# Query stack in four transfers, maxima in pairs three groups ahead, and a new placing of the turn, in a fused attention and expert layer

### Which function is being tuned?

```python
x = x + ln(attention(ln(x)))
x = x + ln(experts(ln(x)))
# attention, for each element
q = rope(h @ Wq + bq); k = rope(h @ Wk + bk); v = h @ Wv + bv   # 16 heads, 4 groups
scores = where(causal, q @ k.T / 4, -inf)
out = softmax(scores) @ v
return out @ Wo + bo
# experts
gates = sigmoid(x @ gate_w + gate_b); top 2, divided by their sum
return x + mlp(x, shared) + sum(value * mlp(x, expert))
```

### Which lines change?

The load of the query stack is cut into four transfers by head groups, each with its own semaphore, and a group's maxima wait for the keys and their own quarter alone. The maxima run three groups ahead, so those of the next element begin in group 1; the maxima of two groups are split, transposed, copied and loaded as one pair, in buffers twice as wide. Nearly all places in MISC, MAX_AT and SIDE are new.

```diff
 MISC = {
-    (0, 8): [("mt", 1, 0)],
-    (1, 4): [("mt", 2, 0)],
-    (1, 6): [("qe", 0, 2)],
-    (1, 7): [("qe", 1, 2)],
-    (2, 1): [("mt", 3, 0)],
-    (2, 2): [("kk", 0, 2)],
-    (3, 2): [("ht", 0, -1), ("mt", 0, 1), ("ht", 1, -1)],
+    (1, 7): [("qe", 0, 2), ("qe", 1, 2)],
+    (1, 8): [("mt", 1, 0)],
+    (2, 8): [("kk", 0, 2)],
+    (3, 5): [("ht", 0, -1), ("ht", 1, -1)],
+    (3, 7): [("rg", 0, -1), ("mt", 0, 1)],
...
-MAX_AT = [[0, 2, 2, 5, 9, 10], [1, 2, 3, 4, 8, 9], [0, 1, 4, 5, 8, 9], [0, 1, 4, 6, 7, 10]]
-SUMS_AT = [10, 3]
+MAX_AT = [[0, 1, 3, 5, 9, 10], [0, 1, 4, 5, 8, 9], [0, 1, 2, 5, 8, 9], [0, 0, 4, 5, 7, 9]]
+SUMS_AT = [10, 5]
 SIDE = {
-    "load_stacks": (1, 7),
-    "load_x_res": (2, 0),
-    "load_x": (0, 6),
-    "store_q0": (2, 7),
+    "load_stacks": (0, 6),
+    "load_x_res": (1, 5),
+    "load_x": (1, 6),
+    "store_q0": (1, 10),
...
-    "norm_proj_a": (1, 7),
-    "norm_proj_b": (1, 7),
+    "norm_proj_a": (1, 9),
+    "norm_proj_b": (1, 9),
...
-                    order.append(((g, e), "M", ((g + 2) % G, u), 0 if g < 2 else 1))
+                    order.append(((g, e), "M", ((g + 3) % G, u), 0 if g < 1 else 1))
...
             def load_stacks(b):
                 sp.dma_start(ks[0:KR, b % 2], k_stack_dram[b % 2].rearrange("k d g t -> (k d) g t")) \
-                    .then_inc(stacks_loaded[b % 2], 16)
-                sp.dma_start(qs[0:KR, b % 2], q_stack_dram[b % 2].rearrange("k d h t -> (k d) h t")) \
-                    .then_inc(stacks_loaded[b % 2], 16)
+                    .then_inc(k_stack_loaded[b % 2], 16)
+                for g in range(G):
+                    heads = slice(g * HG, (g + 1) * HG)
+                    sp.dma_start(qs[0:KR, b % 2, heads], q_stack_dram[b % 2, :, :, heads].rearrange("k d h t -> (k d) h t")) \
+                        .then_inc(q_stack_loaded[b % 2][g], 16)
...
             def score_max(b, g, u):
-                if g == 0 and u == 0:
-                    pe.wait_ge(stacks_loaded[b % 2], PER_LOAD * (b // 2 + 1))
+                if u == 0:
+                    if g == 0:
+                        pe.wait_ge(k_stack_loaded[b % 2], 16 * (b // 2 + 1))
+                    pe.wait_ge(q_stack_loaded[b % 2][g], 16 * (b // 2 + 1))
...
             def score_exp(b, g, u):
-                if u == 0:
-                    pe.wait_ge(negmax_loaded[g % 2], 16 * (2 * b + g // 2 + 1))
+                if u == 0 and g % 2 == 0:
+                    pe.wait_ge(negmax_loaded[g // 2], 16 * (b + 1))
```

More of the change, by code:

```diff
@@ L65 @@
 MISC = {
[L66 to L69, removed]
-    (0, 8): [("mt", 1, 0)],
+    (0, 3): [("xt", 0, 2)],
+    (0, 6): [("xt", 1, 2)],
+    (0, 7): [("ot", 0, -1), ("ot", 1, -1)],
     (0, 9): [("cn", 0, -2), ("at", 0, -1), ("at", 1, -1)],
     (0, 10): [("op", 0, -1)],
-    (1, 3): [("op", 1, -1)],
-    (1, 4): [("mt", 2, 0)],
-    (1, 6): [("qe", 0, 2)],
-    (1, 7): [("qe", 1, 2)],
-    (2, 1): [("mt", 3, 0)],
-    (2, 2): [("kk", 0, 2)],
@@ L79 @@
-    (2, 4): [("vt", 0, 2)],
-    (3, 2): [("ht", 0, -1), ("mt", 0, 1), ("ht", 1, -1)],
-    (3, 3): [("rg", 0, -1)],
-    (3, 5): [("rt", 0, -1)],
-}
-MAX_AT = [[0, 2, 2, 5, 9, 10], [1, 2, 3, 4, 8, 9], [0, 1, 4, 5, 8, 9], [0, 1, 4, 6, 7, 10]]
-SUMS_AT = [10, 3]
+    (1, 1): [("op", 1, -1)],
+    (1, 7): [("qe", 0, 2), ("qe", 1, 2)],
[3 more added lines that the diff above has]
+    (3, 7): [("rg", 0, -1), ("mt", 0, 1)],
+    (3, 9): [("rt", 0, -1)],
@@ L88 @@
+    (3, 10): [("vt", 0, 2)],
+}
+MAX_AT = [[0, 1, 3, 5, 9, 10], [0, 1, 4, 5, 8, 9], [0, 1, 2, 5, 8, 9], [0, 0, 4, 5, 7, 9]]
+SUMS_AT = [10, 5]
 SIDE = {
-    "load_stacks": (1, 7),
-    "load_x_res": (2, 0),
-    "load_x": (0, 6),
-    "store_q0": (2, 7),
[L93 to L96, removed]
+    "load_stacks": (0, 6),
+    "load_x_res": (1, 5),
+    "load_x": (1, 6),
+    "store_q0": (1, 10),
+    "store_h2": (3, 9),
+    "store_q1": (2, 1),
+    "store_k": (3, 9),
+    "scatter0": (0, 9),
@@ L97 @@
     "scatter1": (1, 0),
     "scatter2": (1, 2),
[L99 to L107, removed]
-    "split1c": (3, 1),
-    "split2a": (3, 6),
-    "split2b": (3, 7),
-    "split2c": (3, 7),
-    "norm_proj_a": (1, 7),
-    "norm_proj_b": (1, 7),
-    "norm_2_a": (2, 10),
-    "norm_2_b": (2, 10),
-    "norm_1_a": (3, 10),
-    "norm_1_b": (3, 10),
@@ L118 @@
-    "weigh_choice_a": (0, 4),
-    "weigh_choice_b": (0, 5),
+    "scatter3": (1, 4),
+    "root_proj": (1, 3),
+    "root_2": (1, 10),
+    "root_1": (3, 8),
+    "split0a": (1, 3),
+    "split0b": (1, 5),
+    "split0c": (1, 7),
+    "split1a": (2, 3),
+    "split1b": (2, 5),
+    "split1c": (3, 1),
+    "split2a": (3, 9),
+    "split2b": (3, 9),
+    "split2c": (3, 9),
+    "norm_proj_a": (1, 9),
+    "norm_proj_b": (1, 9),
+    "norm_2_a": (2, 10),
+    "norm_2_b": (3, 2),
+    "norm_1_a": (3, 9),
@@ L120 @@
+    "norm_1_b": (3, 9),
+    "weigh_choice_a": (0, 3),
+    "weigh_choice_b": (0, 6),
     "plan_ends": (0, 9),
     "plan_tiles": (1, 0),
[L122 to L125, removed]
+    "plan_limits": (1, 1),
+    "stats_proj_a": (1, 1),
+    "stats_proj_b": (1, 4),
+    "moments_proj": (1, 6),
     "add_residual_a": (1, 9),
     "add_residual_b": (1, 9),
-    "stats_2_a": (1, 10),
+    "stats_2_a": (1, 9),
     "stats_2_b": (2, 1),
-    "moments_2": (2, 2),
@@ L131 @@
[L131 to L134, removed]
+    "moments_2": (2, 1),
+    "stats_1_a": (2, 7),
+    "stats_1_b": (3, 0),
+    "moments_1": (3, 0),
+    "choose": (3, 10),
 }
@@ L347, in attention_phase @@
         k_parts = k_parts_negmax_t[0:G * DH]
-        negmax_t = k_parts_negmax_t[G * DH:G * DH + PARTS * HG, 0:2]
+        negmax_t = k_parts_negmax_t[G * DH:G * DH + PARTS * 2 * HG, 0:2]
         qs = sb("qs", [P, 2, H, T], BF16)
@@ L351, in attention_phase @@
         va = sb("va", [P, 3, NT, G * 2 * DH])
[L352 to L355, removed]
+        negmax = sb("negmax", [P, 2, NT, 2 * HG])
+        negmax_rest = sb("negmax_rest", [P, NT, 2 * HG])
+        zero_heads = sb("zero_heads", [P, NT, 2 * HG])
+        negmax_parts = sb("negmax_parts", [P, 2, NT, PARTS, 2 * HG], BF16)
         probs = sb("probs", [P, PROBS_COLS])
@@ L406, in attention_phase @@
         parts_stored = [sem(f"parts_stored{k}") for k in range(2)]
-        stacks_loaded = [sem(f"stacks_loaded{k}") for k in range(2)]
+        k_stack_loaded = [sem(f"k_stack_loaded{k}") for k in range(2)]
+        q_stack_loaded = [[sem(f"q_stack_loaded{k}{g}") for g in range(G)] for k in range(2)]
         part_steps = sem("part_steps")
@@ L419, in attention_phase @@
         PER_STORE = 16 * 3 * PARTS
-        PER_LOAD = 16 * 2
         LN1, LN_PROJ, LN2 = range(3)
@@ L453, in store_parts @@
                 if unit == 0 and b >= 2:
-                    sp.wait_ge(stacks_loaded[b % 2], PER_LOAD * (b // 2))
+                    sp.wait_ge(k_stack_loaded[b % 2], 16 * (b // 2))
+                    for g in range(G):
+                        sp.wait_ge(q_stack_loaded[b % 2][g], 16 * (b // 2))
                 for part in range(PARTS):
@@ L472, in load_stacks, with load_negmax @@
                 sp.dma_start(ks[0:KR, b % 2], k_stack_dram[b % 2].rearrange("k d g t -> (k d) g t")) \
-                    .then_inc(stacks_loaded[b % 2], 16)
-                sp.dma_start(qs[0:KR, b % 2], q_stack_dram[b % 2].rearrange("k d h t -> (k d) h t")) \
-                    .then_inc(stacks_loaded[b % 2], 16)
[L477 to L481, removed]
+                    .then_inc(k_stack_loaded[b % 2], 16)
+                for g in range(G):
+                    heads = slice(g * HG, (g + 1) * HG)
+                    sp.dma_start(qs[0:KR, b % 2, heads], q_stack_dram[b % 2, :, :, heads].rearrange("k d h t -> (k d) h t")) \
+                        .then_inc(q_stack_loaded[b % 2][g], 16)
+            def load_negmax(b, pair):
+                sp.wait_ge(a_taken, A_NO["mt", pair, b] + 1)
+                sp.dma_start(qs[KR:KM, b % 2, 2 * HG * pair:2 * HG * (pair + 1), :], negmax_t[:, pair, :]) \
+                    .then_inc(negmax_loaded[pair], 16)
             def load_x(b):
@@ L593, in split, with split_max @@
                     steps.did(pool.tensor_tensor(r, roped_k[:, 0, :], roped_k[:, 1, :], ALU.add))
[L595 to L603, removed]
+            def split_max(b, pair):
+                group = 2 * b + pair
+                src = negmax[:, pair, :, :]
+                parts = [negmax_parts[:, pair, :, k, :] for k in range(PARTS)]
+                pool.wait_ge(d_taken, D_NO["M", (2 * pair + 1, NM - 1), b] + 1)
+                if b >= 1:
+                    pool.wait_ge(a_full, A_NO["mt", pair, b - 1] + 1)
                 steps = Steps(pool, part_steps, 4)
@@ L637, in root @@
                     pool.tensor_tensor(h2_std[:, b, :], var[:, :], out, ALU.mult)
-                    pool.tensor_tensor(h2_mean[:, b, :], moments[:, kind, :, 0], zero_heads[:, 0, :], ALU.add)
+                    pool.tensor_tensor(h2_mean[:, b, :], moments[:, kind, :, 0], zero_heads[:, 0, 0:NT], ALU.add)
```

(23 more changed lines are left out.)

### Where does the old version spend its time?

One profiled execution on the slowest core, in us unless ns is written; L12 is line 12 of the kernel. 1 busy time (PEld: TensorE's weight loads), 2 busy tenths in 40 slices (PEclk: granted clock), 3 DMA queues, 4 the chain that ended last, 5 costly groups with the idle time before them and its releaser, 6 DMA issues. The chain is left out here.

```text
span 2807.0 us, 61663 instructions
## 1 busy us (share of the span) xinstructions
PE 2496.9 (89%) x19054; PEld 1618.9 (58%) x19054; DVE 1937.4 (69%) x5205; ACT 1555.3 (55%) x3484; POOL 1687.5 (60%) x3032
## 2 busy tenths in 40 slices
PE   2899989999998999889989999998928999999997
PEld 1455555555555555555555555554516888888664
DVE  2667767767776776767767767775626777777787
ACT  1466555666555566655655666565613444444564
POOL 4445565665556566656665665554237777667787
PEclk7899998999999899999988999998959999999999
DMA  7233443343344334343443343343125655655897
GB/s 216 74 102 111 125 127 103 111 133 116 108 124 129 103 110 134 111 122 118 135 123 103 118 126 116 110 121 114 62 59 174 182 163 173 189 160 153 280 346 248
DMA packets 278098, 388.07 MB, mean 138 GB/s; under 512 B 26578, under 2 KB 236754, under 8 KB 274580
## 3 DMA queue, kind: packets, MB, share of 16 engines
q1 hardware_dynamic: 250228, 308.55, 37.6%
q0 software_dynamic: 27552, 75.57, 7.8%
HBM read 193.40 MB, written 172.27 MB: 130 GB/s over the span
## 5 line engine op out<-in xcount | busy, mean ns | idle before, releaser
L846 ACT ACTIVATE probs<-ps_a 128x512 f32<-128x512 f32 (+1 forms) x1408 | 740.0, 558 | 499.0 <-PE ps_a L731 490.9
L965 DVE TENSOR_REDUCE negmax<-ps_d 128x2 f32<-128x768 f32 (+3 forms) x768 | 781.1, 1039 | 260.4 <-PE ps_d L715 254.5
L713 PE MATMUL ps_d<-ks,qs 96*128 96x128 bf16 (+3 forms) x2048 | 513.9, 317 | 135.7 <-DMA qs<-q_stack_dram 127.3
L729 PE MATMUL ps_a<-qs,ks 99*128 99x512 bf16 (+3 forms) x2048 | 544.7, 310 | 13.2 <-DMA qs<-k_parts_negmax_t 8.1
L715 PE MATMUL ps_d<-mask_max,ident_bf 128*128 128x128 bf16 x2048 | 422.3, 232 | 0.0
L731 PE MATMUL ps_a<-mask_exp,ident_bf 128*128 128x128 bf16 x2048 | 397.3, 222 | 0.0
L713 PEld LDWEIGHTS ps_d<-ks,qs 96*128 96x128 bf16 x2048 | 212.8, 104 | 313.6 <-DMA qs<-q_stack_dram 138.4
L1333 POOL DMA_INDIRECT y_dram<-ysb,to_row x286 | 281.6, 985 | 116.1 <-POOL pool_cell L197 106.6
L743 PE MATMUL ps_out<-probs,va 128*32 128x512 f32 (+3 forms) x4096 | 329.9, 440 | 0.0
L1406 PE MATMUL ps_gu<-wgu,rows_t 128*128 x1144 | 298.7, 384 | 9.1 <-DVE rows_t L1559 8.9
L729 PEld LDWEIGHTS ps_a<-qs,ks 99*128 99x128 bf16 x2048 | 203.0, 99 | 179.7 <-issue 79.4
(11 more groups left out here) (191 smaller groups left out, 4860.9 us busy)
## 6 DMA issues: line engine op xcount, KB each, us to landing
qs<-q_stack_dram SPq DMA_DIRECT2D x32, 1536.0 KB, 10.8
rows<-sorted_dram SPq DMA_DIRECT2D x286, 129.0 KB
y_in<-y_dram SPq DMA_DIRECT2D x32, 1024.0 KB, 7.6
q_stack_dram<-q_parts SPq DMA_DIRECT2D x64, 384.0 KB, 3.6
x_in<-in_x SPq DMA_DIRECT2D x32, 512.0 KB, 4.2
q_stack_dram<-q_parts SPq DMA_DIRECT2D x64, 256.0 KB, 3.5
x<-in_x SPq DMA_DIRECT2D x32, 512.0 KB, 12.2
h_dram<-h SPq DMA_DIRECT2D x32, 512.0 KB, 2.9
```

The source lines that it names most:

```text
L713: pe.matmul(ps_d[:, number % 2, at:at + width], qs[0:KR, b % 2, h, j * P:(j + 1) * P], ks[0:KR, b % 2, g, 0:width], start=True, stop=False)
L729: pe.matmul(ps_a[:, number % 3, at:at + width], ks[0:KM, b % 2, g, j * P:(j + 1) * P], qs[0:KM, b % 2, g * HG + h0 + k, j * P:T], start=Tr ...
L846: act.activation(probs[:, at:at + nh * width], ps_a[:, number % 3, 0:nh * width], ACT.Exp) \
L965: dve.tensor_reduce(negmax[:, g % 2, j, h0:h0 + nh], src, AX_X, ALU.max, negate=True) \
```

### What were the times without the change?

| | before |
|---|---|
| median of 3 runs | 2,813.61 us |
| profiled execution, and its span | 2,809.15 us, 2,807.0 us |
| granted TensorE clock, mean | 0.926 |
| TensorE, weight loads | 2,496.9 us (89%), 1,618.9 us (58%) |
| VectorE, ScalarE, GpSimd | 1,937.4 us (69%), 1,555.3 us (55%), 1,687.5 us (60%) |
| load of the query stack | 32 times 1,536 KB, median 10.8 us from issue to landing |
| load of the residual rows `x` | 32 times 512 KB, median 12.2 us from issue to landing |

### Faster or slower?

New time over old: 0.9261, so faster.

The changed kernel takes 2,605.76 us (median of 4 runs, 2,602.82 to 2,608.13) against 2,812.64 us of the kernel before: a ratio of 0.9261, 95% interval 0.9245 to 0.9277, or 206.9 us less. The prediction was 2,590 us, in a range of 2,500 to 2,690.

The account below looks back on a forecast made before the run. The prediction took TensorE to bound the attention phase, some 1,900 of 2,807 us. Savings of 117 + 33 + 140 + 28 = 318 us gave 2,495; with some 95 us left for new waits, 2,590 us, range 2,500 to 2,690.

Parts of the forecast that it names:

- bound of 318 us: Attention phase: the most the change could save, 117 + 33 + 140 + 28 us, down to 2,495 us.
- 117 for the stall: TensorE's wait for the query stack at the head of group 2: 31 stalls, 3.8 us a turn, expected to go.
- 33 for the key projection's wait: The key projection's wait for a reduction, 32.9 us, falling in the slow stretch behind the stack stall.
- 140 for the clock: Granted clock of 0.50 for 8.8 us behind the stack stall: 4.4 us a turn, some 140 us in all.
- 28 for the pairs: Pairing takes two of four transposes of maxima from a turn: 0.9 us a turn, 28 us in all.
- 95 us: Held back from the bound, 3 us a turn, for new waits and what clock they cost.
- strongest way to no gain: Residual and paired maxima land late, two stalls of some 3 us a turn, clock falls as before; near 2,830 us; slower 0.03.

### Why the prediction held, and where its sum was off

**The main cause: TensorE no longer waits for the query stack, and keeps its clock.** In the kernel before, every turn stopped for 3.8 us at the first product on the new stack (116.7 us in all), and behind that, in the turn from 602.90 to 611.70 us, the granted clock was 0.50, the 1.2 GHz level, for 8.8 us. That this is the main gain, and not the pairs, the third group of lead or the new placing, was shown by the kernel before with one place changed: with its stack load alone moved nine steps forward, issued 19.7 us ahead of its use, it took 2,556.76 us, 257.7 us less than before and 49 us less than the whole change. Below it is called the early-load kernel. The reverse agrees: the changed kernel with only its stack load held back (and two loads moved out of the way) stalled again for some 2.1 us a turn, lost its clock behind 19 of 31 stalls, and took 2,720.49 us. The Trainium skill, "TensorE: Matmul & The Clock Gate", Part 1, says that "the default state is throttled, and activity releases the throttle"; the traces agree, with 1.00 ahead of the stalls of the kernel before and 0.50 behind most of them.

**The load was issued earlier, but that alone wouldn't have sufficed.** The prediction said that the change asks for the stack half a group or so before its first use, and that this use needs only the keys and a quarter of the queries. In the kernel before, TensorE was ready for the stack 7.2 us after the load's issue (592.28 and 599.46 us) and stood still until the 1,536 KB had landed, 10.5 us after it. In the changed order TensorE gets there 9.5 us after the issue (median; 640.30 and 649.97 us in one turn): 2.3 us more, but still less than one transfer takes. What carries it over the rest is the cut, for the first quarter lands 5.2 us after its issue (median). With one transfer in the changed order 63.8 us of stalls came back and the kernel took 2,685.77 us, 80 us more. So the prediction was right that both are needed; in the early-load kernel, with 19.7 us, one transfer was enough. An earlier place for the load alone would bring little in the changed order as it stands: SyncE issues the keys' store from 636.16 to 638.09 us and their load at 639.91 us, and it waits for that store ahead of the load in every turn (62.3 us in 31 turns). To move the store too wasn't tried.

**The bound of 318 us had the clock too high.** It was 117 for the stall, 33 for the key projection's wait, 140 for the clock and 28 for the pairs. The 140 came from one turn, as half the clock for 8.8 us, some 32 times over. But TensorE worked for only 7.55 of these 8.8 us: the key projection's wait lies in them, so some 16 us (half of 32.9) were counted twice. And the clock was not as low in every turn: over the 9 us behind the stall its mean was 0.50 to 0.57 in 23 turns and 0.69 to 0.82 in 8. The attention phase from 100 us to its end, in the kernel before, the changed one and the early-load one, shows what came:

```profile
100.00:2029.80 1929.80, 1759.94 (x15415) 1066.38 (x15407) 1342.65 (x3088) 1174.83 (x2348) 1110.29 (x2030) 0.92 0.39 115
100.00:1825.90 1725.90, 1643.88 (x15179) 1021.25 (x15180) 1369.29 (x3074) 1131.19 (x2294) 1072.38 (x1778) 0.99 0.43 129
100.00:1772.30 1672.30, 1651.71 (x15402) 1024.47 (x15403) 1325.80 (x3089) 1175.96 (x2348) 1130.27 (x2030) 1.00 0.46 132
```

| us | before | changed | early load |
|---|---|---|---|
| TensorE without a matmul | 169.9 | 82.0 | 20.6 |
| clock not granted while it had one | 109.5 | 15.4 | 6.3 |
| the rest: its work at full clock | 1,650.5 | 1,628.5 | 1,645.4 |

The second row is the share of the clock that was not granted, added up over the times with a matmul; the three rows add up to the phase by their making. So the change brought 88 us of idle time, 94 us of clock where the prediction had 140, and 22 us of work, 204 us together (202 us between the two profiled spans). The early-load kernel brought 149, 103 and 5 us, and its phase has hardly any idle time left to take. The 22 us are in the main the pairs, sized at 28: all transposes of maxima cost 25.2 us in the changed kernel and 50.1 us in the early-load one. The two kernels with one order of products, the changed one and the one with a unit put back, differ by 11 us in this row, so it is no finer than that.

**What was left for new waits was near the right size, in part by luck.** The prediction left 95 us, for residual rows and paired maxima that come late, and for the clock behind them. In this phase 114 of the 318 us did not come: 31 since the clock was sized too high (110 us were lost to it, not 140), 15 of clock that is still lost, 56 for new waits, and 12 of the stalls and the pairs. So part of the margin met an error in the bound, and of the new waits those that it was meant for came to some 4 us. The rows came in time: VectorE's wait for them fell from 64.7 us in 10 turns to nothing. The paired maxima cost 8.3 us, where the load of the maxima had cost 4.7. The largest new wait is one that the prediction did not name: at the third unit of the maxima that stand in group 2 of the turn, TensorE waits 1.6 us a turn for VectorE, 50.0 us in all. The chain in one turn of the changed kernel, on VectorE and then TensorE (start, us, the idle time before in brackets):

```profile
607.04 2.35 DVE L966 TENSOR_REDUCE negmax<-ps_d 128x2 f32<-128x1024 f32 x2
610.25 2.44 DVE L954 TENSOR_TENSOR x<-proj,x 128x512 f32<-128x512 f32 x2 [0.86 <-ACT proj L893]
612.73 0.75 DVE L939 BATCH_NORM_STATS2 stats<-x 128x6 f32<-128x256 f32 x2
613.40 1.80 DVE L966 TENSOR_REDUCE negmax<-ps_d 128x4 f32<-128x512 f32 x2
```

```profile
612.33 0.22 PE L731 MATMUL ps_a<-mask_exp,ident_bf 128*128 128x128 bf16 x1
614.13 0.34 PE L713 MATMUL ps_d<-ks,qs 96*128 96x384 bf16 x1 [1.58 <-DVE negmax L966]
```

VectorE waits for ScalarE's normalisation, then adds the residual, and only at 613.40 us comes to the maxima that stand in group 2, whose third unit TensorE has been ready for since 612.5 us with both buffers full. With that unit put back from step 2 to step 4 the kernel took 2,591.8 us, 14 us less, and the wait 35.0 us; but a usual turn kept its 54.3 us, where the early-load kernel takes 52.8 us, so the place of the product is not what holds the turn. VectorE's chain is what is left to suspect: no run shortened it.

The strongest way to no gain that the prediction named, two late loads of 3 us each and the clock falling as before, did not come. Behind the new wait of 1.6 us the granted clock over 9 us stayed at 1.00 in 24 of 30 turns; in the other 6 it had a mean of 0.81, as here behind the wait that ended at 339.76 us. Four of these turns took 55.7 us instead of 54.3:

```profile
339.76:348.76 9.00, 9.00 (x66) 4.88 (x70) 7.28 (x16) 4.75 (x10) 7.80 (x15) 0.81 0.26 89
```

In the kernel with the unit put back, whose wait is 1.1 us, the clock stayed at 1.00 behind all 30; its 14 us fit that.

### What carries over to other kernels?

When one wait in a turn stops TensorE and the granted clock falls behind it, price the stall and the slow stretch together, count the clock only over time in which TensorE works, and first move the load that ends the wait: here one changed place was worth 257.7 us, and a change of the whole order 206.9. Judge a load by the time from its issue to the moment at which TensorE is ready for it, not to the first use, which the stall puts off: here 7.2 us before and some 9.5 us in the new order, against 10.8 us for one transfer. Once the stall is gone, look at the engine that must take TensorE's results in order: here it came to them late, behind a wait for a third engine and two long sums. And when a wait gets shorter, compare the length of a usual turn before calling the gain its own.

### What did the runs show that I had not expected?

The same residual sum (128 x 512, f32, two operands in SBUF) took a mean of 693 ns in the kernel before with its stack load moved forward, and 1,213 ns in the changed one, over all 64 of each:

```profile
L954 DVE TENSOR_TENSOR x<-proj,x 128x512 f32<-128x512 f32 x64 | 41.7, 693 | 9.9 <-ACT proj L893 9.9
```

```profile
L954 DVE TENSOR_TENSOR x<-proj,x 128x512 f32<-128x512 f32 x64 | 75.0, 1213 | 41.7 <-ACT proj L893 41.7
```

In the changed order GpSimd splits the queries beside it (in the turn above, from 611.08 to 613.70 us, two passes over 128 x 512); in the other kernel it works there on columns of 16. The Trainium skill, "GPSIMD Engine Reference", Specifications, says that GpSimd's SBUF interfaces are shared with VectorE, with contention for instructions of two SBUF inputs; the trace fits that: in the changed kernel the 34 sums that overlap no such pass of GpSimd took 684 to 693 ns, the 30 that overlap one 1,184 to 1,844 ns, and GpSimd's second pass in that turn took 1.49 us, where the median of these passes is 1.16 us. Overlap alone does not decide it, since in the kernel before a sum with such a pass beside it for 680 ns still took 693 ns. The slow sum stands in the chain ahead of the new wait of TensorE, and the 1.1 us that it loses are most of that wait's 1.6 us; no run here moved the split alone, so what it costs the turn is not shown.

Not every stall of about 2 us took the clock: with the stack in one transfer it stayed at 1.00 behind one of 1.7 us, and with the load held back the next 9 us had a mean of 0.81 behind one of 2.14 us. A wait of 1.6 us took it in 6 of 30 turns of the changed kernel, and one of 1.1 us in none. Nor did the clock stay down equally long: behind the stall of 2.14 us TensorE was busy for 8.99 of 9.00 us at that mean of 0.81, while in the kernel before it was at 0.50 for 8.8 us, behind a stall of 3.4 us and with a second wait of 1.25 us in them. Which of the two kept it down is not shown.
